# A fused attention and mixture-of-experts layer: the copies of negated maxima on ScalarE move behind the first exponential of the next step

### What does this kernel compute?

```
xn  = layernorm(x)                                   # x: 2048 tokens x 256
y   = xn + causal_attention(rms(xn))@wo              # 16 heads of 16, rotary q and k, scale 1/4, over 2048 keys
ffn = y + routed_top2_of_8(rms(y)) + gated shared expert
out = x + attention_over_heads_of_one_token(xn) + ffn
```

### What does the change do?

The loop over steps in ScalarE's program called `neg_rows` near the end of step s. It now calls it in step s+1, between that step's first exponential and what follows it (the copy of `o`, where there is one, and the second exponential). The two copies that stood ahead of step 0 are issued ahead of the loop. No other engine's program is altered.

```diff
+            for u in range(NU):
+                if ("neg", u) in TURNS[-1]:
+                    neg_rows(u)
             for s in range(-1, NS + 3):
                 if 0 <= s < NS:
                     exp_pair(s, 0)
+                for kind, u in TURNS.get(s - 1, []) if s > 0 else []:
+                    if kind == "neg":
+                        neg_rows(u)
                 if s - 1 in UNIT_LAST:
...
                     act.activation(wrh[:, :, :], wrraw[:, :, :], ACT.Copy).then_inc(ws_hi, 1)
-                for kind, u in TURNS.get(s, []):
-                    if kind == "neg":
-                        neg_rows(u)
                 for kind, t in a_steps.get(s, []):
```

### What does the profiler show before the change?

The page is one execution under the profiler, slowest core; times in us unless marked ns, Lnnn a source line. Parts: engine busy times, 40 slices in busy tenths (PEclk is TensorE's granted clock), DMA queues, the critical chain, the costliest instruction groups (busy, mean ns, idle before and its releaser), DMA issues.

```text
span 951.1 us, 16183 instructions
## 1 busy us (share of the span) xinstructions
PE 842.2 (89%) x5017; PEld 546.5 (57%) x5017; DVE 661.9 (70%) x1306; ACT 474.9 (50%) x781; POOL 542.6 (57%) x609
## 2 busy tenths in 40 slices
PE   4799568899899998989989999999989999999991
PEld 3577444454445454545444545445568888888881
DVE  7567389889688886888778876845535556555544
ACT  3345300465566564555655666665653443366650
POOL 7957441179577883967977789745140431344431
PEclk9989868999999999999999999999999999999996
DMA  6256899205333396332895201131469900233318
GB/s 224 89 187 211 184 197 120 63 12 158 117 127 101 90 199 173 98 97 82 185 178 169 71 14 70 60 113 51 136 215 237 250 19 28 90 98 104 104 51 265
DMA packets 97401, 119.69 MB, mean 126 GB/s; under 512 B 15335, under 2 KB 78890, under 8 KB 96170
## 3 DMA queue, kind: packets, MB, share of 16 engines
q1 hardware_dynamic: 93918, 110.32, 44.3%
q0 software_dynamic: 3408, 8.43, 2.5%
HBM read 57.66 MB, written 61.71 MB: 126 GB/s over the span
## 4 chain that ended last, share of the span: by engine, by line
PE 44%; issue 21%; POOL 19%; DVE 7%; DMA 4%; ACT 3%; SPq 2%; POOLq 0%; DVEq 0%; ACTq 0%
POOL qkp L920 5%; PE o L1839 5%; PE st L1823 5%; PE mx L1728 5%; DVE mxp L1369 3%; POOL avp L957 3%; POOL avp L939 2%; PE pg L1919 2%; POOL mraw L978 2%; ACT pt L1158 1%; PE pu L1908 1%; PE pg L1920 1%; PE pg L1921 1%; DMA ain<-sa 1%; PE pg L1668 1%
## 5 line engine op out<-in xcount | busy, mean ns | idle before, releaser
L1369 DVE TENSOR_REDUCE mxp<-mx 128x1 f32<-128x512 f32 (+3 forms) x576 | 350.1, 655 | 94.6 <-PE mx L1728 60.9
L1158 ACT ACTIVATE pt<-st 128x1024 f32<-128x1024 f32 (+3 forms) x320 | 274.2, 894 | 155.1 <-PE st L1823 78.4
L1728 PE MATMUL mx<-ks,qs 128*128 128x512 f32 (+3 forms) x640 | 240.1, 427 | 6.6 <-DVE mxp L1369 2.7
L1823 PE MATMUL st<-qs,ks 128*128 128x512 f32 (+3 forms) x640 | 196.3, 392 | 30.4 <-ACT pt L1158 30.0
L1728 PEld LDWEIGHTS mx<-ks,qs 128*128 128x128 f32 x640 | 118.2, 197 | 136.9 <-DVE mxp L1369 108.2
L1839 PE MATMUL o<-pt,v 128*17 128x512 f32 (+3 forms) x1280 | 151.4, 545 | 0.0
L1823 PEld LDWEIGHTS st<-qs,ks 128*128 128x128 f32 x640 | 110.0, 194 | 64.6 <-ACT pt L1158 45.6
L939 POOL TENSOR_TENSOR avp<-aexp,ain 128x256 f32<-128x256 f32 (+1 forms) x64 | 79.9, 1280 | 67.8 <-ACT aexp L1195 67.8
L920 POOL TENSOR_TENSOR qkp<-ain 128x256 f32<-128x256 f32 (+1 forms) x64 | 97.2, 1553 | 21.1 <-DMA ain<-sa 21.1
L957 POOL TENSOR_TENSOR avp<-avp 128x128 f32<-128x128 f32 (+2 forms) x144 | 92.6, 672 | 0.0
L1045 POOL DMA_INDIRECT yrows<-xin,rows x39 | 38.2, 979 | 70.3 <-ACT xin L1247 70.3
(11 more groups left out here) (257 smaller groups left out, 1600.0 us busy)
## 6 DMA issues: line engine op xcount, KB each, us to landing
hrows<-pad SPq DMA_DIRECT2D x17, 1032.0 KB, 8.5
mraw<-wmoe SPq DMA_DIRECT2D x17, 384.0 KB, 4.8
wsp<-mhi SPq DMA_DIRECT2D x17, 384.0 KB, 6.0
wsp<-mraw SPq DMA_DIRECT2D x17, 384.0 KB, 5.7
sa<-asb SPq DMA_DIRECT2D x16, 384.0 KB, 3.1
ain<-sa SPq DMA_DIRECT2D x16, 384.0 KB, 3.6
rows<-hrows SPq DMA_DIRECT2D x39, 129.0 KB, 2.1
qs<-sq SPq DMA_DIRECT2D x18, 256.0 KB
```

The costliest lines, as they stand in the source:

```text
L1158: act.activation(pt[:, s % 2, pr, :, off:CH], st[pr][:, :, off:CH], ACT.Exp).then_inc(exped, 1)
L1369: dve.tensor_reduce(mxp[:, u % 2, r, pairs[0]:pairs[-1] + 1, e, k0 // CH], mx[BANK_AT["piece", i] % 3][:, 0:w * len(pairs)].rearrange("p ( ...
L1728: last = pe.matmul(bank[:, n * w:(n + 1) * w], qs[g % 2][:, pair, e, q0:q0 + P], ks[g % 2][:, pair, k0:k0 + w], start=n == 0, stop=not dia ...
L1823: last = pe.matmul(st[pr][:, e, off:CH], ks[g % 2][:, pr, kb * P:(kb + 1) * P], qs[g % 2][:, pr, e, c * CH + off:(c + 1) * CH], start=True ...
```

### What were the times without the change?

| | |
|---|---|
| median of 3 runs | 952.59 us (947.83 to 953.04) |
| the profiled execution | 952.94 us, span 951.1 us |
| TensorE matmul busy | 842.2 us (89%) |
| VectorE busy | 661.9 us (70%) |
| ScalarE busy | 474.9 us (50%) |
| GpSimd busy | 542.6 us (57%) |
| mean granted TensorE clock | 0.954 of full speed |

### Did it help?

New time over old: 0.9874, so faster.

The changed kernel took 939.51 us in the median of 4 runs (939.0 to 942.05), the kernel before 952.82 us in the median of its 4 (947.83 to 954.45). The ratio is 0.9874, with a 95% interval of 0.9834 to 0.9915: about 12 us less by the ratio, 13.3 us by the medians. The ratios leave out two runs of the experiments that were more than 1.5% above the fastest of their kernel, in a slower state (967.14 and 961.84 us); the medians and ranges include them. The profiled execution of the changed kernel took 942.05 us, its span is 940.2 us, against 951.1 us before. Lines of ScalarE's loop that follow the new call, and all lines of the engines behind it, have moved down by three: L1826 is what L1823 was, L1804 what L1801 was.

The account below looks back on a forecast made before the run. The prediction took TensorE to set the pace, idling mainly for ScalarE's exponentials; 14 waits of about 1.3 us, less 0.3 us each, with clock gains and VectorE losses about equal, gave net 14 us: 938.5 us, between 929 and 949.

Parts of the forecast that it names:

- TensorE sets the pace in the loop, and its idle time comes from ScalarE: From 172 to 300 us: TensorE busy 119.9 of 128 us, waiting 30.0 us for exponentials, 2.7 us for maxima.
- 14 copies with a wait of about 1.3 us each: At ScalarE's copies in the loop: 14 TensorE waits of about 1.3 us each would go.
- About 0.3 us of new waiting at the second tile: At the second score tile, whose exponential still follows the copy: some 0.3 us of new TensorE waiting per copy.
- One or two microseconds back from the clock, as much lost on VectorE: In the loop: one or two us back if clock dips go, about as much lost where VectorE holds up banks.
- The strongest way to a slower kernel, a lower clock with the pauses gone: Over some 520 us: clock 0.96 instead of 0.99, costing 16 us, ending near 955 us; slower by over 0.5%: 0.06.
- The wait could move whole to the second tile: At the second score tile: the wait only moves there, giving no gain; chance of within 0.5%: 0.14.
- the 14 us of the sum: Over the loop: 14 copies at about 1.3 us each, less 0.3 us, give 14 us net gain.

### Why was the prediction right?

The main cause of the 12 us: in the kernel before, ScalarE's queue had, at 14 places, a copy that could not start before TensorE's transposes ended, and behind it the exponential of a score tile that was ready long before. TensorE, which could overwrite that tile only when its exponential was done, stood idle for 1.03 or 1.58 us at 12 of these places, 16.2 us in all (5 x 1.03 + 7 x 1.58). With the exponential ahead of the copy, these waits are gone; at the next tile, whose exponential is still behind the copy, 12 waits of 0.17 to 1.11 us have taken their place, 6.0 us in all. The balance of 10.2 us is most of the 11.4 us by which the loop over steps got shorter; in a second trace of the changed kernel the loop was 15.4 us shorter than before. ScalarE and TensorE did the same work in both. That it is the position that costs, and not the copy, was shown by making each copy three times over: behind the first exponential the kernel took 959.2 us, behind both it took 940.1 us on the same chip, with the same ScalarE busy time in the loop (327.9 and 328.2 us). And with only the first seven copies moved, the waits of 1.03 and 1.58 us were gone at those seven and back at each of the next five.

Point by point:

- **TensorE sets the pace in the loop, and its idle time comes from ScalarE.** Right. The loop shortened with TensorE's idle time; the waits for exponentials fell from 30.0 to 17.4 us.
- **14 copies with a wait of about 1.3 us each.** The mean was right and the count was not. Twelve had such a wait (mean 1.35 us). At the last two, at steps 143 and 151, TensorE has projections or router matmuls to do between the transposes and the next scores, and its wait was 0.16 us or none. The term was 16.2 us, and not 18.2.
- **About 0.3 us of new waiting at the second tile.** The mechanism was right, the size too small: 0.5 us in the mean (6.0 / 12). The estimate counted on maxima being computed in between. At the copies of steps 115 and 131 TensorE has no maxima to compute there, and the wait was 1.10 and 1.11 us; in the earlier ones it was 0.17 to 0.79. With the copies behind both exponentials, these waits were gone as well: 12.7 us of waiting for exponentials were left, and the loop took 509.7 us, against 516.5 and 512.5 in the two traces of the changed kernel. The median, 937.3 us, is lower by 2.2 us, which the spread of the runs does not tell from nothing.
- **One or two microseconds back from the clock, as much lost on VectorE.** The sizes are near, the cause of the first is not shown. TensorE's busy time in the loop fell by 2.4 us, waits for maxima rose by 1.0 us. But with only the first seven copies moved, TensorE was busy for 289.5 us behind the seventh, where the waits were still those of the kernel before, against 292.3 us before and 289.3 us with all moved. So the faster matmuls came without the waits gone, and may be chance. What the sum did not have is the waits for late transfers: for operands of the next group (`sz`), for the rows of maxima, and for exponentials that stand in ScalarE's queue behind the conversion of a block of weights whose transfer is late. Before they made 5.3 us (0.63, 2.53 and 2.14), in the first trace of the changed kernel 6.7 us (2.46, 1.15 and 3.09), in its second 3.6 us (3.07, 0.30 and 0.22). They swing by 3 us with no change in the kernel. With them taken off, the loop took 522.6 us before and 509.8 and 508.9 us in the two traces after.
- **The strongest way to a slower kernel, a lower clock with the pauses gone.** It did not happen. The granted clock over the loop was 0.98 before and after.
- **The wait could move whole to the second tile.** 6.0 of 16.2 us did.

So against the 14 us of the sum stand 13.3 us by the medians, 12 us by the ratio and 10.9 us by the profiled executions. Two of its terms were mis-sized by about 2 us each, and both made the gain too large: twelve places in place of 14, and 6.0 us of waiting left in place of 4.2. Faster matmuls, 2.4 us, made up for part of it. That 938.5 us came within 1 us of the median is therefore in part luck; the mechanism is borne out place by place, the total to within some 3 us.

The Trainium skill, "PSUM — Partial Sum Buffer", section "Engine vs sequencer instructions", says that "ScalarE/VectorE/GpSimdE queues are strict FIFO". By that rule a ready exponential cannot pass a copy that waits, and the traces agree: ScalarE idled 5.49 us ahead of such a copy with the score tile ready, and 3.01 us when the exponential had been issued ahead of it.

### What carries over to other kernels?

In an engine's queue, ask of each instruction that waits for another engine which ready instruction stands behind it, and who wants that one's result next. An engine that is busy for half of the span can still set the pace at such places, and the gain of moving the waiting instruction is read from the waits of the engine that is fed, place by place, not from the idle time of the one that waits (58.5 us ahead of these 14 copies, of which about 10 were worth anything). Put the instruction behind as much as its own consumer can bear: its slack is found by making it longer on purpose and seeing whether the time moves.

### What did the runs show of the hardware?

**Half clock after some short waits.** Of the seven waits of 1.58 us in the kernel before, four were followed by 4 us at a mean granted clock of 0.60 to 0.68, and three were not; after the five waits of 1.03 us the clock stayed at 1.00. The windows of that kernel, first behind two waits of 1.58 us, then behind one of 1.03:

```profile
239.40:243.40 4.00, 4.00 (x20) 1.90 (x19) 1.95 (x3) 1.88 (x3) 0.00 (x0) 0.60 0.65 218
280.50:284.50 4.00, 4.00 (x25) 2.50 (x23) 3.10 (x7) 3.35 (x5) 1.84 (x2) 1.00 0.61 218
251.40:255.40 4.00, 3.56 (x24) 2.19 (x24) 1.55 (x3) 3.89 (x5) 0.00 (x0) 1.00 0.32 122
```

In the first trace of the changed kernel none of the 12 short waits was followed by a lower clock, but two longer ones were (2.46 and 3.09 us, each with 4 us at 0.50). In its second trace one wait of 1.10 us was, with 4 us at 0.57. With three copies behind the first exponential it was 5 of 13 waits; with only the first seven copies moved, one of the four waits of 1.58 us (0.72 over 4 us). The clock also fell with no wait ahead of it: at 682.9 us of the kernel before, where TensorE had just run 2.7 us of router matmuls with 10 columns each, it was 0.50 from 682.9 to 686.3 us. By an estimate from the first window above, 4 us at 0.60 with TensorE busy throughout cost 1.6 us of matmuls at full clock, so a wait of 1.58 us can cost as much again. In the loop, the clock record of the trace has 27.3 us at half clock with three copies behind the first exponential and 17.1 us in the changed kernel. Half of the difference, 5.1 us, is an estimate of what the slow matmuls cost, and it fits the 5.2 us of busy time that the three copies added on top of their waits; no run tests it by itself. The 2.4 us that the change gave back can't be put down to the waits that are gone, since a stretch that kept them ran as fast (289.5 us of busy time against 292.3 before). What decides whether a wait is followed by half clock was not tried. The Trainium skill, "TensorE: Matmul & The Clock Gate", section "What's actually happening", lists two states of the clock, 1.2 and 2.4 GHz. The traces agree: the 0.50 of two stretches is the lower one, and a value between is a stretch with both (the 0.57 to 0.72 above).

**The spread of one kernel.** The kernel before took from 945.83 to 959.52 us in 12 runs of one session (961.84 us in a thirteenth), a spread as large as the gain. In these 12 runs the lowest granted clocks, 0.954 and 0.955, went with 959.07 and 959.52 us, clocks of 0.963 and above with 945.83 to 953.26 us. For a change of 1%, the waits of the trace told more than four timed runs.
